# Another order of the SBUF buffers in a three-layer graph convolution in split float32

## Chip, cores and metric

One core of one Trainium2 chip. The metric is the device time of one execution, in microseconds (us). Times are medians over several executions.

## The reference

16 graphs, each with 512 nodes, 256 features and a weighted adjacency matrix of 512 x 512. Three layers, a residual and a layer norm:

```python
def _gcn_layer(x, adj, W, b):
    support = jnp.einsum('bnf,fh->bnh', x, W)
    return jnp.einsum('bnm,bmh->bnh', adj, support) + b
x1 = jax.nn.relu(_gcn_layer(x, adj, W1, b1))
x2 = jax.nn.relu(_gcn_layer(x1, adj, W2, b2))
out = _layernorm(x + _gcn_layer(x2, adj, W3, b3), axis=-1)
```

x is (16, 512, 256), adj (16, 512, 512), each W (256, 256), each b (256,), all float32. The layer norm subtracts the mean over the features and divides by sqrt(var + 1e-5).

## The kernel before

Every matrix is kept as a sum of two float32r tensors, `hi` (a rounded copy) and `lo` (what is left), and every product is made of three passes, hi x hi, hi x lo and lo x hi, all added in one bank of PSUM (`three_passes`, lines 288 to 292). Every matmul takes 128 x 128 stationary elements and streams 256 or 512 columns of the moving operand. Each has a weight load of its own in the trace (PEld rows).

One graph is six products, 156 matmuls in all. A name without suffix stands for `hi` and `lo`:

- `aggregate` (lines 313 to 337): ax^T = x^T adj^T. Stationary `x_hi`, `x_lo`, moving `adjT`, 24 matmuls of 512 columns into `acc_a`.
- `hidden2` (373 to 381): h2^T from stationary `s2` and moving `adjT`, 24 matmuls of 512 columns into `acc_b`.
- `dense1` (339 to 349): h1^T from stationary `w` and moving `axT`, 12 matmuls of 512 columns into `acc_c`.
- `support3` and `support2` (351 to 371): s3 and s2 from stationary `h2T` or `h1T` and moving `w`, 24 matmuls of 256 columns each, into `acc_a` and `acc_b`.
- `output` (388 to 399): the third layer from stationary `adjT` and moving `s3`, 48 matmuls of 256 columns into `acc_c`.

TensorE works on two graphs at a time. One step of its loop (`step`, lines 417 to 423) is `aggregate` of the next graph, `hidden2` of this one, `dense1` of the next, `support3` of this one, `support2` of the next, `output` of this one. So the results of a product are taken out of PSUM while TensorE is on the other graph's product. ScalarE writes each `hi` from PSUM to SBUF (lines 469, 476, 485; for h1 and h2 it first adds the bias and applies relu in place, line 482). VectorE subtracts it from the bank and writes `lo` (lines 560 and 571), turns the adjacency (554), makes `x_hi` (598), adds the residual and makes the layer norm (600 to 652). GpSimd makes `x_lo` (240), adds b3 to `x_rows` (247) and computes the inverse root (255). SP's queue loads `adj_raw` and `x_rows` three graphs ahead and stores `y`. Graph 0 and the last two graphs have code of their own before and behind the loop; the first two adjacencies are turned by TensorE (lines 299 and 309), with `adj_raw` as one operand and the identity `ident` as the other. The order on each engine is that of the program, with semaphores between them.

The SBUF buffers are allocated one behind another, in the order in which they are written down (lines 79 to 113). As the kernel before is built, each begins where the last one ends, rounded up to a multiple of 32 bytes. In bytes of each partition: `ident` is at 16512, `w_raw` at 18048, `adjT_hi` of the first slot at 65152, `x_rows` at 114304, `x_hi` at 126592, `h1T_hi` at 142976, `h2T_hi` at 151168, `s2_hi` at 159360, `s3_hi` at 167552, `y` at 175744, `b1_col` at 188032, `b2_col` at 188064, `minus_half` at 188096. All buffers up to `b1_col` have a size that is a multiple of 512 bytes and begin at a multiple of 128 bytes. Slices that a matmul takes are shifted by multiples of 512 bytes.

Of the kernel before, what the change touches and what calls it, by code (L numbers as in the profile page):

```python
# [34 lines left out]
P = 128  # L35
SLOTS = 3
# [10 lines left out]
F32R = mybir.dt.float32r  # L47


def gcn_resnorm(nc, x, adj, W1, b1, W2, b2, W3, b3, out):  # L50
    B, N, F = x.shape
    MT = N // P
    FT = F // P
# [14 lines left out]
    with ExitStack() as ctx:  # L68
        def sb(name, shape, dt=F32):
            return ctx.enter_context(nc.sbuf_tensor(name, shape, dt))  # L70
# [15 lines left out]
        adjT_hi = [sb(f"adjT_hi{s}", [P, MT, N], F32R) for s in range(SLOTS)]  # L86
        adjT_lo = [sb(f"adjT_lo{s}", [P, MT, N], F32R) for s in range(SLOTS)]
        x_rows = [sb(f"x_rows{s}", [P, MT, F]) for s in range(SLOTS)]
        x_hi = sb("x_hi", [P, MT, F], F32R)
        x_lo = sb("x_lo", [P, MT, F], F32R)  # L90
        axT_hi = sb("axT_hi", [P, FT, N], F32R)
        axT_lo = sb("axT_lo", [P, FT, N], F32R)
        h1T_hi = sb("h1T_hi", [P, FT, N], F32R)
        h1T_lo = sb("h1T_lo", [P, FT, N], F32R)
        h2T_hi = sb("h2T_hi", [P, FT, N], F32R)
        h2T_lo = sb("h2T_lo", [P, FT, N], F32R)
        s2_hi = sb("s2_hi", [P, MT, F], F32R)
        s2_lo = sb("s2_lo", [P, MT, F], F32R)
        s3_hi = sb("s3_hi", [P, MT, F], F32R)
        s3_lo = sb("s3_lo", [P, MT, F], F32R)  # L100
        y = [sb(f"y{s}", [P, MT, F]) for s in range(SLOTS)]
        b1_col = sb("b1_col", [P, FT])
        b2_col = sb("b2_col", [P, FT])
        minus_half = sb("minus_half", [P, PER_BANK])
        stats = sb("stats", [P, MT, 6])
        mean_sum = sb("mean_sum", [P, MT])
# [632 lines left out]
```

## Time and profile before

| | |
|---|---|
| median of 3 runs | 423.35 us (423.25 to 424.02) |
| the profiled execution | 423.42 us, of which the span of the instructions 421.6 |
| TensorE busy | 410.4 us, 97% of the span, 2533 matmuls |
| VectorE, ScalarE, GpSimd busy | 308.6, 173.7, 102.6 us |
| mean granted TensorE clock | 0.995 |
| HBM | 26.48 MB read, 8.39 MB written |

The span is the time from the first to the last instruction of the program. Busy time is the sum of an engine's instructions with overlaps counted once. A matmul is drawn from its start to a modelled end which lies within the next one's time, so the pace of TensorE is read from one start to the next. The granted clock is the share of full speed that TensorE was given.

### The profile page before, as it was taken

The numbers are of one execution on the slowest core, as the hardware profiler recorded it, in microseconds if no ns is written. First come the engines' busy times: TensorE is split into PE (matmuls) and PEld (weight loads), VectorE is DVE, ScalarE is ACT, GpSimd is POOL, SyncE is SP. The second block draws the span as 40 slices with busy tenths as digits, with TensorE's granted clock in tenths as the row PEclk, the third lists the DMA queues.
The fourth block names the chain that finished last, engine by engine and source line by source line (L and its number), as shares of the span: only waits on it lengthen the run. The fifth ranks groups of instructions, "written<-read, shape, count | busy, mean of one in ns | idle before, by whom it ended". The sixth has DMA issues, their size and how long they took to land.

```text
span 421.6 us, 6953 instructions
## 1 busy us (share of the span) xinstructions
PE 410.4 (97%) x2533; PEld 368.9 (88%) x2533; DVE 308.6 (73%) x653; ACT 173.7 (41%) x292; POOL 102.6 (24%) x76
## 2 busy tenths in 40 slices
PE   7899999999999999999999999999999999999993
PEld 4789989898898989989898898989989898998993
DVE  3645877959688695977959687795977869685556
ACT  3626263352625516163352625426163451625230
POOL 3042212323023232212323122232302223121022
PEclk9999999999999999999999999999999999999997
DMA  7784063170714517053260804417062361101003
GB/s 231 214 160 71 1 143 58 52 147 25 155 19 117 82 50 149 9 141 50 76 123 25 171 3 123 76 50 149 25 143 33 101 101 42 57 2 50 2 2 100
DMA packets 135805, 35.06 MB, mean 83 GB/s; under 512 B 117104, under 2 KB 134768, under 8 KB 135792
## 3 DMA queue, kind: packets, MB, share of 16 engines
q1 hardware_dynamic: 135648, 34.74, 37.0%
q8 instruction: 9, 0.15, 0.1%
q10 hardware_dynamic: 144, 0.13, 0.1%
q14 instruction: 4, 0.03, 0.0%
HBM read 26.48 MB, written 8.39 MB: 83 GB/s over the span
## 4 chain that ended last, share of the span: by engine, by line
PE 92%; DVE 2%; DMA 2%; SPq 1%; issue 1%; POOL 1%; ACT 0%; DVEq 0%; POOLq 0%
PE acc_b L290 10%; PE acc_b L292 10%; PE acc_b L291 10%; PE acc_c L290 10%; PE acc_c L292 10%; PE acc_c L291 10%; PE acc_a L292 5%; PE acc_a L291 5%; PE acc_a L290 5%; PE acc_a L328 5%; PE acc_a L329 5%; PE acc_a L332 5%; DMA adj_raw<-in_adj 2%; DVE y L652 1%; POOL x_lo L240 1%
## 5 line engine op out<-in xcount | busy, mean ns | idle before, releaser
L240 POOL TENSOR_TENSOR x_lo<-x_rows,x_hi 128x1024 fp32r<-128x1024 f32 x15 | 36.2, 2413 | 160.9 <-DVE x_hi L598 150.4
L290 PE MATMUL acc_c<-s_hi,adjT_hi 128*128 128x256 f32 x248 | 70.2, 283 | 0.1
L291 PE MATMUL acc_c<-s_lo,adjT_hi 128*128 128x256 f32 x248 | 70.2, 283 | 0.0
L292 PE MATMUL acc_c<-s_hi,adjT_lo 128*128 128x256 f32 x248 | 70.2, 283 | 0.0
L476 ACT ACTIVATE axT_hi<-acc_a 128x512 fp32r<-128x512 f32 x32 | 19.2, 599 | 106.6 <-PE acc_a L292 105.4
L255 POOL TENSOR_TENSOR rstd<-var_eps,minus_half 128x2 f32<-128x2 f32 (+1 forms) x34 | 24.8, 730 | 148.2 <-DVE var_eps L626 143.9
L469 ACT ACTIVATE adjT_hi<-turned 128x512 fp32r<-128x512 f32 x62 | 36.6, 598 | 55.9 <-DVE turned L554 50.1
L652 DVE TENSOR_SCALAR y<-y,mean,rstd 128x256 f32<-128x256 f32 x60 | 50.8, 888 | 4.7 <-POOL rstd L255 4.7
L290 PE MATMUL acc_b<-adjT_hi,s_hi 128*128 128x512 f32 x128 | 49.8, 389 | 0.0
L291 PE MATMUL acc_b<-adjT_lo,s_hi 128*128 128x512 f32 x128 | 49.8, 389 | 0.0
L292 PE MATMUL acc_b<-adjT_hi,s_lo 128*128 128x512 f32 x128 | 49.8, 389 | 0.0
L290 PEld LDWEIGHTS acc_c<-s_hi,adjT_hi 128*128 128x128 f32 x248 | 47.6, 192 | 0.3 <-issue 0.3
L291 PEld LDWEIGHTS acc_c<-s_lo,adjT_hi 128*128 128x128 f32 x248 | 47.6, 192 | 0.0
L292 PEld LDWEIGHTS acc_c<-s_hi,adjT_lo 128*128 128x128 f32 x248 | 47.6, 192 | 0.0
L571 DVE TENSOR_TENSOR h2T_lo<-acc_b,h2T_hi 128x512 fp32r<-128x512 f32 x32 | 22.1, 691 | 28.5 <-ACT h2T_hi L485 28.5
L560 DVE TENSOR_TENSOR adjT_lo<-turned,adjT_hi 128x512 fp32r<-128x512 f32 x62 | 40.0, 685 | 2.8 <-ACT adjT_hi L469 0.8
L571 DVE TENSOR_TENSOR s_lo<-acc_b,s_hi 128x512 fp32r<-128x512 f32 x32 | 20.6, 686 | 25.4 <-ACT s_hi L476 25.4
L328 PE MATMUL acc_a<-adjT_hi,x_hi 128*128 128x512 f32 x96 | 37.7, 392 | 1.2 <-POOL x_lo L274 1.0
L247 POOL TENSOR_TENSOR x_rows<-x_rows,b_rows 128x1024 f32<-128x1024 f32 x16 | 38.2, 2389 | 0.0
L571 DVE TENSOR_TENSOR h1T_lo<-acc_c,h1T_hi 128x512 fp32r<-128x512 f32 x32 | 22.1, 691 | 21.4 <-ACT h1T_hi L485 21.4
L329 PE MATMUL acc_a<-adjT_hi,x_lo 128*128 128x512 f32 x96 | 37.6, 391 | 0.0
L290 PE MATMUL acc_b<-w_hi,h1T_hi 128*128 128x256 f32 x128 | 36.4, 285 | 0.4 <-DVE h1T_lo L571 0.4
(83 smaller groups left out, 968.8 us busy)
## 6 DMA issues: line engine op xcount, KB each, us to landing
adj_raw<-in_adj SPq DMA_DIRECT2D x60, 256.0 KB, 4.5
out_y<-y SPq DMA_DIRECT2D x31, 256.0 KB, 2.2
x_rows<-in_x SPq DMA_DIRECT2D x15, 512.0 KB, 3.6
adj_raw<-in_adj SPq DMA_DIRECT2D x1, 1024.0 KB, 7.7
w_raw<-in_W SPq DMA_DIRECT2D x3, 256.0 KB, 4.4
x_rows<-in_x SPq DMA_DIRECT2D x4, 128.0 KB, 4.1
b_rows<-in_b SPq DMA_DIRECT2D x1, 512.0 KB, 12.7
out_y<-y SPq DMA_DIRECT2D x1, 128.0 KB, 2.1
```

The source lines that it names most:

```text
L240: nc.gpsimd.tensor_tensor(x_lo[:], x_rows[s][:], x_hi[:].bitcast(F32), ALU.subtract).then_inc(x_lo_ready, 1)
L247: nc.gpsimd.tensor_tensor(x_rows[s][:], x_rows[s][:], b3_rows[:], ALU.add).then_inc(x_biased, 1)
L255: nc.gpsimd.tensor_tensor(rstd[:, mine], var_eps[:, mine], minus_half[:, :len(tiles)], ALU.pow).then_inc(rstd_ready, 1)
L290: nc.tensor.matmul(acc, st_hi, mv_hi, start=start, stop=False)
L291: nc.tensor.matmul(acc, st_hi, mv_lo, start=False, stop=False)
L292: return nc.tensor.matmul(acc, st_lo, mv_hi, start=False, stop=stop)
L328: nc.tensor.matmul(acc[:], hi, adjT_hi[s][:, k], start=k == 0, stop=False)
L329: nc.tensor.matmul(acc[:], lo, adjT_hi[s][:, k], start=False, stop=False)
L469: nc.scalar.activation(adjT_hi[u % SLOTS][:, k], source[:], ACT.Copy).then_inc(adjT_hi_ready, 1)
L560: nc.vector.tensor_tensor(adjT_lo[s][:, k], source[:], adjT_hi[s][:, k].bitcast(F32), ALU.subtract).then_inc(adjT_lo_ready, 1)
L571: nc.vector.tensor_tensor(lo[half], acc[half][:], hi[half].bitcast(F32), ALU.subtract).then_inc(lo_ready, 1)
L652: last = nc.vector.tensor_scalar(y[s][:, n], y[s][:, n], mean[:, n:n + 1], rstd[:, n:n + 1], ALU.subtract, ALU.mult)
```

## The change

The lines that allocate `y`, `b1_col`, `h2T_hi`, `h2T_lo`, `s2_hi`, `s2_lo` and `b2_col` move ahead of `x_hi`. Shapes, types and all instructions stay as they are. The order behind `x_rows` becomes: `y`, `b1_col` (8 bytes), `h2T`, `s2`, `b2_col` (8 bytes), `x_hi`, `x_lo`, `axT`, `h1T`, `s3`, `minus_half`.

```diff
--- before.py
+++ after.py
@@ -86,21 +86,21 @@
         adjT_hi = [sb(f"adjT_hi{s}", [P, MT, N], F32R) for s in range(SLOTS)]
         adjT_lo = [sb(f"adjT_lo{s}", [P, MT, N], F32R) for s in range(SLOTS)]
         x_rows = [sb(f"x_rows{s}", [P, MT, F]) for s in range(SLOTS)]
+        y = [sb(f"y{s}", [P, MT, F]) for s in range(SLOTS)]
+        b1_col = sb("b1_col", [P, FT])
+        h2T_hi = sb("h2T_hi", [P, FT, N], F32R)
+        h2T_lo = sb("h2T_lo", [P, FT, N], F32R)
+        s2_hi = sb("s2_hi", [P, MT, F], F32R)
+        s2_lo = sb("s2_lo", [P, MT, F], F32R)
+        b2_col = sb("b2_col", [P, FT])
         x_hi = sb("x_hi", [P, MT, F], F32R)
         x_lo = sb("x_lo", [P, MT, F], F32R)
         axT_hi = sb("axT_hi", [P, FT, N], F32R)
         axT_lo = sb("axT_lo", [P, FT, N], F32R)
         h1T_hi = sb("h1T_hi", [P, FT, N], F32R)
         h1T_lo = sb("h1T_lo", [P, FT, N], F32R)
-        h2T_hi = sb("h2T_hi", [P, FT, N], F32R)
-        h2T_lo = sb("h2T_lo", [P, FT, N], F32R)
-        s2_hi = sb("s2_hi", [P, MT, F], F32R)
-        s2_lo = sb("s2_lo", [P, MT, F], F32R)
         s3_hi = sb("s3_hi", [P, MT, F], F32R)
         s3_lo = sb("s3_lo", [P, MT, F], F32R)
-        y = [sb(f"y{s}", [P, MT, F]) for s in range(SLOTS)]
-        b1_col = sb("b1_col", [P, FT])
-        b2_col = sb("b2_col", [P, FT])
         minus_half = sb("minus_half", [P, PER_BANK])
         stats = sb("stats", [P, MT, 6])
         mean_sum = sb("mean_sum", [P, MT])
```

## Rows read from the trace of the kernel before

**Rows 1.** The page: span, busy time of each engine, granted clock by slices, chain.

```profile
span 421.6 us, 6953 instructions
PE 410.4 (97%) x2533; PEld 368.9 (88%) x2533; DVE 308.6 (73%) x653; ACT 173.7 (41%) x292; POOL 102.6 (24%) x76
...
PEclk9999999999999999999999999999999999999997
...
PE 92%; DVE 2%; DMA 2%; SPq 1%; issue 1%; POOL 1%; ACT 0%; DVEq 0%; POOLq 0%
PE acc_b L290 10%; PE acc_b L292 10%; PE acc_b L291 10%; PE acc_c L290 10%; PE acc_c L292 10%; PE acc_c L291 10%; PE acc_a L292 5%; PE acc_a L291 5%; PE acc_a L290 5%; PE acc_a L328 5%; PE acc_a L329 5%; PE acc_a L332 5%; DMA adj_raw<-in_adj 2%; DVE y L652 1%; POOL x_lo L240 1%
```

**Rows 2.** Busy time by stretches of one graph each: length, busy (instructions), clock, DMA.

```profile
core 0: us, PE busy (x) PEld busy (x) DVE busy (x) ACT busy (x) POOL busy (x), PEclk, DMA share, GB/s
199.47:224.61 25.14, 25.14 (x159) 22.78 (x158) 19.57 (x42) 10.69 (x18) 6.28 (x4) 1.00 0.40 83
224.61:249.75 25.14, 25.14 (x159) 22.78 (x158) 19.58 (x42) 10.68 (x18) 6.28 (x4) 1.00 0.39 83
249.75:274.89 25.14, 25.14 (x159) 22.78 (x158) 19.57 (x42) 10.69 (x18) 6.28 (x4) 1.00 0.40 83
```

**Rows 3.** Timeline, TensorE in `hidden2`: start us, us, instruction.

```profile
204.93 0.39 PE L290 MATMUL acc_b<-adjT_hi,s_hi 128*128 128x512 f32 x1
205.16 0.39 PE L291 MATMUL acc_b<-adjT_lo,s_hi 128*128 128x512 f32 x1
...
210.15 0.39 PE L292 MATMUL acc_b<-adjT_hi,s_lo 128*128 128x512 f32 x1
210.37 0.39 PE L290 MATMUL acc_c<-axT_hi,w_hi 128*128 128x512 f32 x1
```

**Rows 4.** Timeline, TensorE from `support3` to the next graph's first matmul.

```profile
212.87 0.39 PE L292 MATMUL acc_c<-axT_hi,w_lo 128*128 128x512 f32 x1
213.09 0.28 PE L290 MATMUL acc_a<-w_hi,h2T_hi 128*128 128x256 f32 x1
213.21 0.28 PE L291 MATMUL acc_a<-w_lo,h2T_hi 128*128 128x256 f32 x1
213.32 0.28 PE L292 MATMUL acc_a<-w_hi,h2T_lo 128*128 128x256 f32 x1
213.44 0.28 PE L290 MATMUL acc_a<-w_hi,h2T_hi 128*128 128x256 f32 x1
...
224.48 0.28 PE L292 MATMUL acc_c<-s_hi,adjT_lo 128*128 128x256 f32 x1
224.60 0.40 PE L328 MATMUL acc_a<-adjT_hi,x_hi 128*128 128x512 f32 x1
```

**Rows 5.** Timeline, weight loads and matmuls of the prologue: transposes, and behind a stall.

```profile
18.21 1.02 PEld L309 LDWEIGHTS turned<-ident,adj_raw 128*128 128x128 f32 x8
...
18.45 1.03 PE L309 MATMUL turned<-ident,adj_raw 128*128 128x128 f32 x8
19.34 0.39 PE L290 MATMUL acc_b<-w_hi,h1T_hi 128*128 128x256 f32 x1
...
20.71 0.39 PE L290 MATMUL acc_b<-w_hi,h1T_hi 128*128 128x256 f32 x1 [0.39 <-DVE h1T_lo L571]
20.94 0.28 PE L291 MATMUL acc_b<-w_lo,h1T_hi 128*128 128x256 f32 x1
...
21.41 0.28 PE L292 MATMUL acc_b<-w_hi,h1T_lo 128*128 128x256 f32 x1
```

**Rows 6.** Timeline, TensorE: the matmuls of `aggregate` behind its first.

```profile
224.84 0.40 PE L329 MATMUL acc_a<-adjT_hi,x_lo 128*128 128x512 f32 x1
...
225.53 0.62 PE L332 MATMUL acc_a<-adjT_lo,x_hi 128*128 128x512 f32 x2
225.99 0.39 PE L328 MATMUL acc_a<-adjT_hi,x_hi 128*128 128x512 f32 x1
```

**Rows 7.** Busy time by stretches of 12 matmuls in `output`.

```profile
219.30:220.50 1.20, 1.20 (x12) 1.20 (x11) 1.19 (x2) 0.47 (x1) 0.00 (x0) 1.00 0.00 0
221.30:222.50 1.20, 1.20 (x12) 1.20 (x12) 1.13 (x2) 1.16 (x2) 0.00 (x0) 1.00 0.00 0
...
223.10:224.30 1.20, 1.20 (x12) 1.20 (x12) 1.17 (x4) 0.00 (x0) 0.00 (x0) 1.00 0.00 0
```

**Rows 8.** Timeline, other engines on the moved buffers in the same graph.

```profile
211.26 0.60 ACT L485 ACTIVATE h2T_hi<-acc_b 128x512 fp32r<-128x512 f32 x1
...
211.90 0.69 DVE L571 TENSOR_TENSOR h2T_lo<-acc_b,h2T_hi 128x512 fp32r<-128x512 f32 x1 [0.94 <-ACT h2T_hi L485]
214.62 0.69 DVE L571 TENSOR_TENSOR h1T_lo<-acc_c,h1T_hi 128x512 fp32r<-128x512 f32 x1 [0.67 <-ACT h1T_hi L485]
216.44 1.29 DVE L571 TENSOR_TENSOR s_lo<-acc_a,s_hi 128x512 fp32r<-128x512 f32 x2 [0.53 <-ACT s_hi L476]
...
215.99 2.42 POOL L240 TENSOR_TENSOR x_lo<-x_rows,x_hi 128x1024 fp32r<-128x1024 f32 x1 [10.47 <-DVE x_hi L598]
```

**Rows 9.** Timeline, end of the kernel.

```profile
414.90 0.28 PE L292 MATMUL acc_c<-s_hi,adjT_lo 128*128 128x256 f32 x1
...
417.43 1.38 DVE L652 TENSOR_SCALAR y<-y,mean_var,rstd 128x256 f32<-128x256 f32 x4
417.57 0.67 POOL L255 TENSOR_TENSOR rstd<-var_eps,minus_half 128x1 f32<-128x1 f32 x1 [0.65 <-DVE var_eps L642]
418.23 0.88 SPq L194 DMA_DIRECT2D out_y<-y  x2
418.84 0.38 ACTq L544 DMA_DIRECT2D out_y<-y  x1
```

## The prediction

> **What bounds the kernel now.** I read the page first: of a span of 421.6 us TensorE is busy for 97%, and in the chain that ended last it holds 92%, nearly all of it matmuls of lines 290 to 332 [rows 1]. The change touches no instruction, so the next question is what one graph costs. The busy time by stretches shows three graphs in a row at 25.14 us each, with TensorE busy for all of it at granted clock 1.00, VectorE for 19.6 us, ScalarE for 10.7 and GpSimd for 6.3 [rows 2]. By the code a graph holds 156 matmuls: 60 with 512 columns (24 in `aggregate`, 24 in `hidden2`, 12 in `dense1`) and 96 with 256 columns (24 in each `support`, 48 in `output`). Each loads its own weights.
>
> Busy time hides the pace, since a matmul is drawn longer than its turn, so I read start against start. In `hidden2` 24 matmuls go from 204.93 to 210.37: 5.44 / 24 = 0.2267 us each [rows 3]. From the second matmul of `support3` (213.21) to the next graph's first (224.60) there are 95, 11.39 / 95 = 0.1199 us each [rows 4]. At 2.4 GHz, the level that clock 1.00 stands for, 512 columns stream in 213.3 ns and 256 in 106.7. So both sizes carry the same surcharge: 226.7 - 213.3 = 13.4 ns and 119.9 - 106.7 = 13.2 ns. Check: 60 x 226.7 + 96 x 119.9 = 25.11 us of the 25.14. The surcharge is 156 x 13.3 = 2.07 us a graph, 2496 x 13.3 = 33.2 us in 16 graphs. It goes with the matmul and not with its columns, so it could come from the weight load beside it, which is the same for both sizes. That is the only pool of time that this change can reach.
>
> **The change part by part.** It removes, adds and moves no instruction, wait or DMA, on SP's and GpSimd's queues too; only addresses change. In the kernel before, as built, `x_hi` begins at byte 126592 of each partition, `h2T_hi` at 151168, and all operands of matmuls are 0 modulo 128. `b1_col` stands at 188032 and `minus_half`, two bias columns behind, at 188096, so a bias column of 8 bytes takes up 32. After the change `h2T` and `s2` therefore lie at remainder 32 and `x_hi`, `x_lo`, `axT`, `h1T`, `s3` at 64; `adjT`, `w`, `x_rows` and `y` stay at 0. Each of the six products has one operand at 0 and the other at 32 (`hidden2`, `support3`) or 64 (the four others). The steps:
>
> 1. TensorE's two reads, weights and moving operand. No row shows two operands at different remainders, so the price has to be bounded. *Best end*: the surcharge goes. The eight transposes from 18.45 us, also a weight load each, take 0.89 / 8 = 0.111 us, and their loads 0.11 apiece [rows 5]. So 256 columns may come down to 0.109 or so, 11 ns less; taking 11 ns for 512 columns as well, 2496 x 11 = 27.5 us. *Worst end*: the reads now disturb each other more. The slowest paced matmuls without a wait are the first of `aggregate`: six go from 224.60 to 225.99, 1.39 us against 6 x 0.2267 = 1.36, 5 ns more each [rows 4, 6]; 2496 x 5 = 12.5 us lost. I take 0. The reason is the row nearest to a conflict in memory: through `output` 12 matmuls fit each 1.20 us with VectorE busy 1.19 and ScalarE 0.47, with 1.13 and 1.16, and with 1.17 and 0.00 [rows 7]. VectorE and ScalarE then read or write SBUF at addresses that run through every remainder, against TensorE's reads, and the count does not move; the 95 matmuls over all of it average the same 0.1199 [rows 4]. A memory that made readers wait by their address would show there. The same holds over DMA: the pace of all three graphs is one number with 0.40 of DMA time beside it [rows 2].
>
> The SBUF page of the Trainium skill (SBUF — State Buffer, Who interferes with whom) states that TensorE has one read port for the moving operand and one for weights, independent, and that TensorE waits on nobody. By that the sum is 0. The page TensorE: Matmul & The Clock Gate (Wait — 56ns, not 53.3ns?) puts the warm pace at N / 2.4 + 2.5 ns; this trace disagrees, with 13.3 in the place of 2.5, and if the change brought TensorE to that figure the gain would be 2496 x 10.8 = 27.0 us.
>
> 2. VectorE, ScalarE and GpSimd. They write the moved buffers and read them back: 0.69 us a `h2T_lo`, `h1T_lo` or half of `s_lo`, 0.60 an `h2T_hi`, 2.42 for `x_lo` [rows 8]. Priced at nothing, as all remainders stay multiples of 32 bytes. If they did get slower, the cover is this: `h2T_lo` ends at 212.59 and its second half is wanted 6 matmuls into `support3`, at about 213.81; `h1T_lo` ends at 215.31, wanted 6 into `support2`, about 216.68; `s_lo` for `output` ends at 217.73, wanted at 218.84; `x_lo` ends at 218.41, wanted at 224.60 [rows 4, 8]. That is 1.1 us or more each time, so an operation of 0.69 us could grow by half without cost. The same slack bears a faster TensorE: even with the whole surcharge gone the 12 matmuls of `dense1` or 24 of `support3` over those chains shrink by 0.13 to 0.27 us. So a gain on step 1 would be a gain in the span.
>
> 3. DMA. `adj_raw` and `x_rows` keep their addresses; `y`, `b1_col` and `b2_col` move by whole 32 bytes. Price 0. The end, from the last matmul at 414.90 us to 421.6, is VectorE's and GpSimd's work and a store [rows 9], and depends on none of the moved operands of products.
>
> Sum: 0. The profiled execution took 423.42 us, 421.6 of span and 1.8 around it; the median of the three runs, 423.35, is 0.07 below. I forecast 423.35. About 0.2%, 0.85 us, is what a measurement of this kernel can tell from no change; it is 0.34 ns per matmul.
>
> **Rivals.** *A, the change doesn't do what it says* (the bias columns don't shift what follows, or the allocator places by another rule): also 423.35. The addresses before speak against it. Chance 0.04.
>
> *B, the surcharge is a collision of the two reads at equal remainder.* For it: both streams start together on each matmul, always at remainder 0, and the surcharge is equal for 256 and 512 columns, as a collision with a weight load of constant size would be. Also for it, the surcharge is not rigid where the phase of the streams is another: the first three matmuls of `support3` go from 213.09 to 213.44, 0.117 each, and right behind a stall four go from 20.94 to 21.41, 0.1175 each, 2.4 ns less than 0.1199 [rows 4, 5]. Against it: rows 7. Its price: as behind the stall, 2496 x 2.4 = 6.0 us, 417.4; half the surcharge, 2496 x 6.65 = 16.6 us, 406.8; all that the transposes allow, 27.5 us, 395.9. As one number I take the middle one, 406.8. Chance 0.30.
>
> *C, slower: the new distance makes the streams collide.* The moving stream covers 256 columns, 1024 bytes, while the load covers 128 weights, 512 bytes, so starting 64 bytes apart one may run into the other where today they start side by side. Its place is every paced matmul; its price 5 ns, as in the rows of `aggregate` [rows 4, 6], 12.5 us, 435.9. It decides from 0.34 ns per matmul. Against it rows 7 again. Chance 0.16.
>
> **How the numbers follow.** The forecast has 0.50, A 0.04, together 0.54 within 0.2%; B 0.30 faster, C 0.16 slower. The likeliest case alone would range from 422.5 to 424.2. For 8 in 10 the range has to reach into B: its chance lies spread from 395.9 to 422.5, and down to 404 it holds 0.21; up to 426 C adds 0.05. 0.54 + 0.21 + 0.05 = 0.80.
>
> **What would show it.** In the profile after, 24 matmuls of `hidden2` should again take 5.44 us, the 95 from `support3` on 11.39, and a graph 25.14. A graph of 24.1 (156 x 6.65 ns less) is B, one of 25.92 (156 x 5 ns more) is C. If `hidden2` and `support3` (32 bytes apart) changed otherwise than the rest (64 apart), the distance would matter, not only its being there. Slower rows for `h2T_lo` or `x_lo` with an unchanged graph would say that step 2 was wrong but covered. The forecast is wrong if the pace of either size moves by over 0.4 ns.

## The result

The changed kernel takes 425.8 us (median of 6 runs, 425.26 to 426.4), the kernel before 423.6 (6 runs); the ratio is 1.0048, interval 1.0037 to 1.0059. It is slower by half a per cent, outside what counts as no change here (0.2%) and inside the range, 404 to 426 us.

From the page after, with TensorE just as busy as before [rows 1]:

```profile
span 423.5 us, 6953 instructions
PE 412.2 (97%) x2533; PEld 365.7 (86%) x2533; DVE 309.1 (73%) x653; ACT 173.9 (41%) x292; POOL 102.4 (24%) x76
```

One graph, from the first matmul of `aggregate` to the next one, by stretches (columns as in [rows 2]; 1.00 is the granted clock, 0.39 the DMA share):

```profile
200.30:225.56 25.26, 25.26 (x159) 22.58 (x157) 19.60 (x42) 10.69 (x18) 6.26 (x4) 1.00 0.39 83
```

25.26 us against 25.14 [rows 2]. The loop has 14 full steps of this kind, 14 x 0.12 = 1.7 us of the 1.9 between the spans, 423.5 against 421.6; the rest falls to the two ends. The granted clock (1.00) and the DMA share (0.39 and 0.40) did not move. So the loss is in TensorE's pace. Where in the graph it is, the first matmul of each product shows (timeline; in order `aggregate`, `hidden2`, `dense1`, `support3`, `support2`, `output`, next graph; before: [rows 3, 4, 6]):

```profile
200.30 0.40 PE L328 MATMUL acc_a<-adjT_hi,x_hi 128*128 128x512 f32 x1
...
205.90 0.40 PE L290 MATMUL acc_b<-adjT_hi,s_hi 128*128 128x512 f32 x1
...
211.50 0.40 PE L290 MATMUL acc_c<-axT_hi,w_hi 128*128 128x512 f32 x1
...
214.25 0.28 PE L290 MATMUL acc_a<-w_hi,h2T_hi 128*128 128x256 f32 x1
...
217.08 0.28 PE L290 MATMUL acc_b<-w_hi,h1T_hi 128*128 128x256 f32 x1
...
219.91 0.28 PE L290 MATMUL acc_c<-s_hi,adjT_hi 128*128 128x256 f32 x1
...
225.56 0.40 PE L328 MATMUL acc_a<-adjT_hi,x_hi 128*128 128x512 f32 x1
```

`hidden2` takes 5.60 us where it took 5.44: 233.3 ns a matmul, 6.7 more. The 96 matmuls of 256 columns from 214.25 to 225.56 take 11.31 us, 117.8 ns each, where they took 119.9. So the longer matmuls lost and the shorter ones gained: a loss of 0.32 us a graph and a gain of 0.20. Worked out from all starts between 50 and 350 us (mean ns from start to start, here and in the table at the end; the last column is the length of one graph in us):

| | aggregate | hidden2 | dense1 | support3 | support2 | output | graph us |
|---|---|---|---|---|---|---|---|
| before | 227.8 | 226.7 | 226.7 | 119.7 | 120.0 | 120.0 | 25.14 |
| after | 233.2 | 233.4 | 229.5 | 117.9 | 117.9 | 117.7 | 25.26 |

The operations of the other engines kept their lengths [rows 8]:

```profile
213.02 0.69 DVE L571 TENSOR_TENSOR h2T_lo<-acc_b,h2T_hi 128x512 fp32r<-128x512 f32 x1 [1.09 <-ACT h2T_hi L485]
...
215.77 0.69 DVE L571 TENSOR_TENSOR h1T_lo<-acc_c,h1T_hi 128x512 fp32r<-128x512 f32 x1 [0.69 <-ACT h1T_hi L485]
...
217.14 2.40 POOL L240 TENSOR_TENSOR x_lo<-x_rows,x_hi 128x1024 fp32r<-128x1024 f32 x1 [10.66 <-DVE x_hi L598]
```

### The profile page after: what moved, and what is told of

Its sections match the earlier page's. It is cut to its first block, busy times and chain, and to the rows that moved or that the text cites. A ratio compares the mean times of both kernels' runs of the same rounds, so it can differ in the third digit from the quotient of the medians.

```text
span 423.5 us, 6953 instructions
## 1 busy us (share of the span) xinstructions
PE 412.2 (97%) x2533; PEld 365.7 (86%) x2533; DVE 309.1 (73%) x653; ACT 173.9 (41%) x292; POOL 102.4 (24%) x76
## 4 chain that ended last, share of the span: by engine, by line
PE 92%; DVE 2%; DMA 2%; SPq 1%; issue 1%; POOL 1%; ACT 0%; DVEq 0%; POOLq 0%
PE acc_b L290 10%; PE acc_b L292 10%; PE acc_b L291 10%; PE acc_c L292 10%; PE acc_c L290 10%; PE acc_c L291 10%; PE acc_a L291 5%; PE acc_a L290 5%; PE acc_a L292 5%; PE acc_a L329 5%; PE acc_a L328 5%; PE acc_a L332 5%; DMA adj_raw<-in_adj 2%; DVE y L652 1%; POOL x_lo L240 1%
## 5 line engine op out<-in xcount | busy, mean ns | idle before, releaser
L290 PE MATMUL acc_c<-s_hi,adjT_hi 128*128 128x256 f32 x248 | 69.3, 279 | 0.2 <-DVE s_lo L571 0.2
L291 PE MATMUL acc_c<-s_lo,adjT_hi 128*128 128x256 f32 x248 | 69.2, 279 | 0.0
L290 PEld LDWEIGHTS acc_c<-s_hi,adjT_hi 128*128 128x128 f32 x248 | 46.4, 187 | 0.4 <-issue 0.3
L291 PEld LDWEIGHTS acc_c<-s_lo,adjT_hi 128*128 128x128 f32 x248 | 46.6, 188 | 0.0
L292 PEld LDWEIGHTS acc_c<-s_hi,adjT_lo 128*128 128x128 f32 x248 | 46.6, 188 | 0.0
L554 DVE STREAM_TRANSPOSE turned<-adj_raw 128x512 f32<-128x512 f32 x56 | 36.6, 699 | 0.0
```

Of the source, the lines that this page charges most:

```text
L290: nc.tensor.matmul(acc, st_hi, mv_hi, start=start, stop=False)
L291: nc.tensor.matmul(acc, st_hi, mv_lo, start=False, stop=False)
L292: return nc.tensor.matmul(acc, st_lo, mv_hi, start=False, stop=stop)
L554: nc.vector.transpose(turned[k % 2][:], adj_raw[s][:, k]).then_inc(squares_turned, 1)
```

## The experiments

Below, a distance is how many bytes the weights start past the moving operand, modulo 256. It has a sign: in the changed kernel it is 64 in `aggregate` and `support2` and 32 in `hidden2` and `support3`, but 192 in `dense1` and `output`, where the moving operand (`axT`, `s3`) is the one that lies 64 bytes further. Most of the expectations count without the sign, the first one modulo 128, and call these two 64 as well.

Two theories stood against each other: T1, each product's pace is set by the distance of its two operands; and T4, the pace hangs on what ran before, and addresses only tip it. Rivals were that each operand's own place counts (T2) or merely equal against unequal (T3).

**both32**: everything moved together.

```diff
+        pad = sb("pad", [P, 8])
         ident = sb("ident", [P, P])
```

> One 32-byte pad ahead of all buffers: every operand, w and adjT too, lies at remainder 32, so the two operands of each product are at equal remainders again, only not at 0. Theory T1 (the pace of a product is set by the distance of its two operands modulo 128): as before, ratio to the kernel before 1.000 +- 0.002, 512-column matmuls every 226.7 ns, 256-column every 120.0. Rival T2 (the remainder of each operand by itself matters, not the distance): moves like the change, ratio 1.003 to 1.008, or some other way, with paces other than 226.7 and 120.0.

Ratio 1.0001 (0.9992 to 1.0011). `hidden2`, then the 96 matmuls of 256 columns:

```profile
205.73 0.39 PE L291 MATMUL acc_b<-adjT_hi,s_hi 128*128 128x512 f32 x1
...
211.17 0.39 PE L291 MATMUL acc_c<-axT_hi,w_hi 128*128 128x512 f32 x1
...
213.89 0.28 PE L291 MATMUL acc_a<-w_hi,h2T_hi 128*128 128x256 f32 x1
...
225.40 0.40 PE L329 MATMUL acc_a<-adjT_hi,x_hi 128*128 128x512 f32 x1
```

5.44 us and 11.51 us as before. Moved together by 32 bytes the operands keep their pace: T2 falls.

**all32 and all64**: one pad of 8 or 16 words ahead of `x_hi` (a word is 4 bytes; the edit of all64 is shown). Four products are then at distance 32 or 64, `dense1` and `output` at 224 or 192.

```diff
+        pad = sb("pad", [P, 16])
         x_hi = sb("x_hi", [P, MT, F], F32R)
```

> One 32-byte pad ahead of x_hi: all of x, axT, h1T, h2T, s2, s3 at remainder 32, w and adjT at 0. In the changed kernel the products at distance 32 took 233.3 ns (hidden2, 512 columns) and 117.9 (support3, 256), those at 64 took 234 (aggregate), 230 (dense1), 117.6 (support2, output). T1 by distance: hidden2 and support3 stay at 233.3 and 117.9; the other four now take what a distance of 32 gives, so 233 and 118 again if 32 and 64 bytes act alike: ratio 1.004 to 1.006. Rival T3 (only equal or unequal counts): exactly the same, 1.005. If the amount of the distance matters, the paces of aggregate and support2 differ from those in the changed kernel by over 1 ns.

> One 64-byte pad ahead of x_hi: all six products at distance 64. T1: aggregate 234, dense1 230, support2 and output 117.6 as in the changed kernel; hidden2 and support3 as a product at 64 has it, 233 to 234 and 117.6: ratio 1.005. Rival T3 the same, 1.005. Theory T4 (the pace hangs on what ran before, the order of starts of the two streams, and addresses only tip it): some product changes its pace though its own distance did not.

all32 gave 1.0046 (1.003 to 1.0063), as expected. Its `dense1` took 233.1 ns and its `output` 116.5, where the changed kernel had 229.5 and 117.7: not only unequal operands count, but by how much, which speaks against T3. all64 gave 0.9969 (0.996 to 0.9979), faster, against the expectation. Its timeline shows two graphs that differ, with the same code and addresses (starts of `support3`, `support2`, `output`, next graph, twice):

```profile
212.94 0.28 PE L291 MATMUL acc_a<-w_hi,h2T_hi 128*128 128x256 f32 x1
...
215.68 0.28 PE L291 MATMUL acc_b<-w_hi,h1T_hi 128*128 128x256 f32 x1
...
218.40 0.28 PE L291 MATMUL acc_c<-s_hi,adjT_hi 128*128 128x256 f32 x1
...
223.84 0.39 PE L329 MATMUL acc_a<-adjT_hi,x_hi 128*128 128x512 f32 x1
...
237.80 0.28 PE L291 MATMUL acc_a<-w_hi,h2T_hi 128*128 128x256 f32 x1
...
240.62 0.28 PE L291 MATMUL acc_b<-w_hi,h1T_hi 128*128 128x256 f32 x1
...
243.45 0.28 PE L291 MATMUL acc_c<-s_hi,adjT_hi 128*128 128x256 f32 x1
...
249.10 0.40 PE L329 MATMUL acc_a<-adjT_hi,x_hi 128*128 128x512 f32 x1
```

The three products of 256 columns take 2.74, 2.72 and 5.44 us in one graph and 2.82, 2.83 and 5.65 in the next: about 113.3 ns a matmul or 117.8, by turns. The changed kernel had the slow pace all the time in `support2` and `output`, at the same distances of 64 and 192. That is T4, on top of a distance that does count. Two such paces at one distance are called modes below, and the stream that ran just before is the entry.

**probe_map and probe_map2**: the pace by itself. Series of 40 matmuls, each behind a short wait, weights shifted against the moving operand.

```python
mm = nc.tensor.matmul(acc[i % 2][:, :cols], st[word][:, so + P * (k % 4):so + P * (k % 4) + P],
                      mv[:, mo + 512 * (k % 2):mo + 512 * (k % 2) + cols], start=True, stop=True)
```

> Leaves the whole computation out: it copies x to the output and beside that runs 21 series of 40 matmuls, each behind a short wait of TensorE, first one to warm the clock, then 512 columns and 256 columns with the weights at 0, 16, 32, 48, 64, 80, 96, 112, 128 and 256 bytes past a multiple of 512 and the moving operand at a multiple of 512. T1: at 0, 128 and 256 bytes 226.7 and 120.0 ns; at 32 and 64 bytes 233 and 118. If the surcharge were a collision of the two reads that a distance can avoid, some distance gives under 216 or 110. T4: the series settle after a few matmuls into one pace whatever the distance, or into several by turns.

> Leaves the computation out as the first map did; weights at 144, 160, 176, 192, 208, 224, 240, 4 and 8 bytes past the moving operand, then the moving operand 64 bytes past the weights, then both shifted by 64, for 512 and 256 columns. If only the distance modulo 256 counts: the moving operand ahead by 64 gives what weights at 192 give, and both shifted gives 226.7 and 120.0. If the memory is told apart in units of 16 bytes, 4 and 8 bytes give what 0 gives.

Whole series in the timeline (start, length; the names say the distance in bytes: 0, 64, 128, 256 for 512 columns, then for 256 columns):

```profile
25.06 9.36 PE L129 MATMUL acc<-mv,st_zero 128*128 128x512 f32 x40 [0.27 <-ACT small L119]
...
64.29 9.60 PE L129 MATMUL acc<-mv,st_sixtyfour 128*128 128x512 f32 x40 [0.27 <-ACT small L119]
...
103.73 9.59 PE L129 MATMUL acc<-mv,st_hundredtwentyeight 128*128 128x512 f32 x40 [0.27 <-ACT small L119]
...
113.59 9.36 PE L129 MATMUL acc<-mv,st_twohundredfiftysix 128*128 128x512 f32 x40 [0.27 <-ACT small L119]
...
123.22 5.05 PE L129 MATMUL acc<-mv,st_zero 128*128 128x256 f32 x40 [0.27 <-ACT small L119]
...
144.31 4.82 PE L129 MATMUL acc<-mv,st_sixtyfour 128*128 128x256 f32 x40 [0.27 <-ACT small L119]
...
165.23 5.01 PE L129 MATMUL acc<-mv,st_hundredtwentyeight 128*128 128x256 f32 x40 [0.27 <-ACT small L119]
...
170.50 5.05 PE L129 MATMUL acc<-mv,st_twohundredfiftysix 128*128 128x256 f32 x40 [0.27 <-ACT small L119]
```

Then from probe_map2, 192 bytes, the moving operand 64 bytes further, and both operands 64 bytes further:

```profile
54.16 9.44 PE L131 MATMUL acc<-mv,st_oneninetytwo 128*128 128x512 f32 x40 [0.27 <-ACT small L121]
...
112.83 9.45 PE L131 MATMUL acc<-mv,st_movedbysixtyfour 128*128 128x512 f32 x40 [0.27 <-ACT small L121]
...
122.54 9.36 PE L131 MATMUL acc<-mv,st_bothbysixtyfour 128*128 128x512 f32 x40 [0.27 <-ACT small L121]
...
148.07 4.98 PE L131 MATMUL acc<-mv,st_oneninetytwo 128*128 128x256 f32 x40 [0.27 <-ACT small L121]
...
179.53 4.97 PE L131 MATMUL acc<-mv,st_movedbysixtyfour 128*128 128x256 f32 x40 [0.27 <-ACT small L121]
...
184.77 5.05 PE L131 MATMUL acc<-mv,st_bothbysixtyfour 128*128 128x256 f32 x40 [0.27 <-ACT small L121]
```

A series is 39 turns and one drawn matmul, so 9.36 against 9.60 us is 6 ns a turn, the unsettled start included. Means once the pace has settled: 512 columns, 226.7 ns at 0 and 256 bytes and nothing lower anywhere (228.3 at 240, 228.9 at 192, 233.2 at 64, 233.5 at 128); 256 columns, 120.0 at 0 and 256, 113.3 at 64, 115.6 at 8, 116.6 to 120.1 at the others. So 128 bytes is not 0: the period seen is 256. The moving operand 64 bytes further gives what 192 gives (9.45 and 9.44 us; 4.97 and 4.98), both shifted gives what 0 gives. 4 and 8 bytes differ from 0, so the step is finer than 16 bytes. No distance brought 512 columns under 226.7 or 256 under 113.3.

With the sign kept, the map accounts for five of the six products of the changed kernel within 0.6 ns: 233.2 in `aggregate` (map at 64: 233.2), 229.5 in `dense1` (192: 228.9), 117.7 in `output` (192: 117.8), and `hidden2` and `support3` at 32 bytes, 233.4 and 117.9 (map: 233.4 and 118.2). Only `support2` differs, 117.9 where the map has 113.3 at 64. For all32, `dense1` is within 0.2 ns of the map at 224 (233.3), `output` is 1.3 ns below it (117.8).

**probe_turns**: what runs before, and bfloat16.

> Leaves the computation out too. Series of 24 matmuls of 256 columns at distance 64, each right behind another series without a wait: 12 to 15 matmuls of 512 columns at distance 0, 12 and 13 at 64, 12 and 13 of 256 columns at 0 and at 32; then bfloat16 series of 512 and 256 columns at 0, 32, 64 and 128 bytes. T1: always 113.3 within some 5 matmuls. T4: 113.3 or 117.7 according to what ran before. For bfloat16, if the surcharge belongs to the float32r weight load: under 5 ns over 213.3 and 106.7 at every distance.

Five of its series, 24 matmuls each: 256 columns at 64 bytes behind 12 and behind 13 matmuls of 512 columns at 64, and behind 12 of 256 columns at 32; bfloat16 with 512 columns (at 64 bytes) and with 256 (at 0):

```profile
50.57 2.99 PE L142 MATMUL acc<-mv,st_shifted 128*128 128x256 f32 x24
...
56.96 2.89 PE L142 MATMUL acc<-mv,st_shifted 128*128 128x256 f32 x24
...
71.31 2.88 PE L142 MATMUL acc<-mv,st_shifted 128*128 128x256 f32 x24
...
89.54 5.35 PE L142 MATMUL acc<-mv_bf,st_bfone 128*128 128x512 bf16 x24 [0.27 <-ACT small L130]
...
106.41 2.79 PE L142 MATMUL acc<-mv_bf,st_bftwo 128*128 128x256 bf16 x24 [0.27 <-ACT small L130]
```

One matmul more in front decides between 117.8 and 113.3 ns. Behind 512 columns at distance 0 it was 117.8 for 12, 13, 14 and 15, behind 256 columns at 0 also 117.8, and behind 256 columns at 32 it was 113.3, for 12 and 13 alike. So 64 bytes has two modes, and `support2` in the changed kernel was in the slow one. Its own entry, 256 columns at 32, gave the fast mode in this probe, so the kind of entry alone does not tell the mode. bfloat16 takes (5.35 - 0.39) / 23 = 215.7 ns and 109.2 at each distance tried, which by the slices was 0, 64, 128 and 256 bytes and not what the expectation says. So of the 13.3 ns of surcharge 11 go with float32r operands, which have twice the bytes, weights and moving operand alike; no run separates the two. The 2.4 left agree with the 2.5 that the Trainium skill gives (TensorE: Matmul & The Clock Gate, Wait — 56ns, not 53.3ns?).

**only512 and gain_part**: the two sides of the change apart. In only512 h1T, h2T and s3 move ahead of `x_hi` with a pad of 16 words between, so that x, axT and s2 lie 64 bytes further and the products of 256 columns stay at 0; gain_part (below) keeps the change's places for h2T (32), h1T and s3 (64) and leaves x, axT, s2 at 0.

```diff
         s2_lo = sb("s2_lo", [P, MT, F], F32R)
+        pad = sb("pad", [P, 8])
+        h2T_hi = sb("h2T_hi", [P, FT, N], F32R)
...
+        pad_h = sb("pad_h", [P, 8])
+        h1T_hi = sb("h1T_hi", [P, FT, N], F32R)
...
```

> The reverse: x, axT and s2 at distance 64, h1T, h2T and s3 at 0. By the product, T1: 48 x 233.3 + 12 x 230 + 96 x 120 = 25.48 us a graph, 0.34 us or 16 x 0.34 = 5.4 us more than before, ratio 1.013. If the loss of the 512-column products in the changed kernel came from the 256-column ones before them and not from their own distance, ratio under 1.005.

> One part of the change alone: h2T at 32, h1T and s3 at 64 as in the change, but x, axT and s2 stay at distance 0. If the change is the sum of a loss in the 512-column products and a gain in the 256-column ones: the first three at 226.7, the last three at 117.7 to 118, graph 24.92 us, 0.22 less than before, 3.5 us in all, ratio 0.992. If the 256-column products were quicker in the changed kernel only for what the 512-column ones left them: 120 and 1.000.

only512: 1.0122 (1.0105 to 1.0139), as expected, with `aggregate` and `hidden2` at 233 and 256 columns at 120.0 as before. The loss stands by itself. gain_part: 0.9832 (0.9816 to 0.9848), twice the gain that was expected. Starts of `support3`, `support2`, `output` and the next graph:

```profile
235.24 0.28 PE L292 MATMUL acc_a<-w_hi,h2T_hi 128*128 128x256 f32 x1
...
238.08 0.28 PE L292 MATMUL acc_b<-w_hi,h1T_hi 128*128 128x256 f32 x1
...
240.80 0.28 PE L292 MATMUL acc_c<-s_hi,adjT_hi 128*128 128x256 f32 x1
...
246.24 0.39 PE L330 MATMUL acc_a<-adjT_hi,x_hi 128*128 128x512 f32 x1
```

`support3` takes 2.84 us as in the changed kernel, but `support2` and `output` 2.72 and 5.44, the fast mode, where the changed kernel had 2.83 and 5.65 at the same distances. The parts do not add: 0.34 us lost and 0.51 gained by themselves would make -0.17 a graph, together they made +0.12. `support2` was entered from `support3` at 32 bytes in both kernels, at 118.2 ns here and 117.9 there, and yet took the fast mode here and the slow one there.

**mix64, mix192, h192**: the 512-column products at 0 and the others away from it. In mix64 `support3` and `support2` are at 64 and `output` at 192, in mix192 all three at 192, in h192 `support3` and `support2` alone, with a pad of 48 words behind s3. mix64 is

```diff
         s2_lo = sb("s2_lo", [P, MT, F], F32R)
+        pad = sb("pad", [P, 16])
+        h1T_hi = sb("h1T_hi", [P, FT, N], F32R)
...
```

and mix192 has s3 behind that pad and h1T, h2T behind a second one of 32 words.

> x, axT and s2 left at the remainder of adjT and w (the three products with 512 columns at distance 0), h1T, h2T and s3 64 bytes further (the three with 256 columns at distance 64). T1 with the map (512 columns: 226.7 at 0, 233 elsewhere; 256 columns: 113.3 at 64, 120 at 0): graph 60 x 226.7 + 96 x 113.3 = 24.48 us, 16 x 0.66 = 10.6 us less than before, ratio 0.975. T4 (at distance 64 the series has two modes, 113.3 and 117.7, and what runs before picks one): if entered from distance 0 it stays in the slow one, graph 24.9 us, ratio 0.991; by turns 0.983.

> As mix64, but with the distance of the 256-column products turned round: h1T and h2T 192 bytes past w, s3 64 past adjT, so that the weights lie 192 bytes past the moving operand (modulo 256) in support3, support2 and output. By the fine map a stream that comes from 512 columns at distance 0 goes into the mode of 113.3 ns there at once. Graph 60 x 226.7 + 96 x 113.3 = 24.48 us, plus some 0.03 for the way back: 0.63 us less than before, 10 us in 16 graphs, about 413.5 us, ratio 0.976. If the mode isn't held in the kernel (other buffers for hi and lo, waits between): 117.8, ratio 0.993 like mix64.

> Only h1T and h2T moved, by 192 bytes; s3 stays at distance 0. If each product's pace is its own: support3 and support2 113.3, output 120.0 again after a few matmuls, the 512-column products 226.7: graph 24.82 us, 0.32 less than before, 5.1 us in all, ratio 0.988. If the mode is carried over from one product to the next against the distance, output is under 118.

0.9932 (0.9914 to 0.995; T4 had 0.991, T1 0.975), 0.9922 (0.9908 to 0.9936) and 0.9955 (0.994 to 0.997), all in the slow mode of 117.7 to 117.9; in h192 `output` went back to 119.8, so the mode is not carried to distance 0. mix192 and h192 missed (0.976 and 0.988 expected): the fine map (probe_fine, below) had entered 192 bytes from a stream of 512 columns that had not settled, with 236, 228 and 233 ns in its last turns; behind 16 settled ones the same distance took 117.8 (probe_entry, below).

**probe_fine and probe_entry**: which distances have one mode. All series follow each other without a wait.

```python
RUNS = [("warm", 0, 512, 24, True)] + [
    run for d in range(64)
    for run in (("even", 0, 512, 10, False), ("shifted", d, 256, 20, False))]
```

> Leaves the computation out. One stream without waits: 10 matmuls of 512 columns at distance 0, then 20 of 256 columns with the weights d bytes past the moving operand, for d = 0, 4, 8 ... 252. The entry is that of support3 in mix64, so at 64 bytes the slow mode, 117.8. If the two modes belong to 64 bytes alone, every other distance gives the pace of the maps (120.0 at 0, 115.6 at 8, 118.2 at 32, 116.6 at 208); if the entry counts there too, they differ. Open: whether some distance gives 113 to 114 from this entry; then the kernel with its 256-column products there takes 60 x 226.7 + 96 x 113.5 = 24.5 us a graph.

> Leaves the computation out. 24 matmuls of 256 columns at distances of 8, 12, 28, 64, 76, 88, 180, 192 and 208 bytes, each right behind four kinds of stream: 16 of 512 columns at 0, 16 of 256 at 0, 16 of 256 at 32, 13 of 512 at 64. If 64 and 192 bytes have two stable modes, they give 117.7 or 113.3 by the entry. If 76, 88 and 180 have the fast one alone, they end in 113.3 from all four. If 8 bytes has one mode only, 115.6 from all four.

In the fine map 76, 88, 180 and 192 bytes came to 113.3 ns; 0 was 120.0 and the worst, 204, 123.3. Series of 24 from probe_entry, two at 64 bytes and two at 76, each time behind 512 columns at 0 and behind 512 at 64:

```profile
84.84 2.99 PE L114 MATMUL acc<-mv,st_shifted 128*128 128x256 f32 x24
...
100.17 2.90 PE L114 MATMUL acc<-mv,st_shifted 128*128 128x256 f32 x24
...
106.55 2.90 PE L114 MATMUL acc<-mv,st_shifted 128*128 128x256 f32 x24
...
121.57 2.89 PE L114 MATMUL acc<-mv,st_shifted 128*128 128x256 f32 x24
```

At 64: 2.99 and 2.90 us (2.99 behind 256 columns at 0 or 32, where probe_turns had 2.88 behind those at 32), so two modes. At 76: 2.90 or less from all four entries. 88, 180 and 192 have two as well, which for 88 and 180 was not expected; 8 (115.6), 12, 28 and 208 (116.7) had one.

**mix76 and mix76s**: h1T and h2T at 76; s3 such that `output` is at 180, or at 76.

```diff
-        h1T_hi = sb("h1T_hi", [P, FT, N], F32R)
+        h1T_hi = sb("h1T_hi", [P, FT * N + 64], F32R)[:, 19:19 + FT * N].rearrange("p (t n) -> p t n", t=FT)
...
```

> h1T, h2T and s3 start 76 bytes past w and adjT (support at distance 76, output at -76, which is 180 modulo 256), the rest stays at 0. In the fine map both 76 and 180 came to 113.3 within 4 matmuls. If they have this mode alone: graph 60 x 226.7 + 96 x 113.3 = 24.5 us, 10 us less in all, ratio 0.976. If they too have a slow mode for this entry, 117 to 119: ratio 0.992 to 0.998.

> As mix76, but s3 starts 180 bytes past adjT, so that the weights of output too lie 76 bytes past the moving operand (modulo 256). By the series of entries 76 has one mode from all four entries, 180 has a slow one behind 256 columns, and output in mix76 took 117.2. Output should come to 113.3: graph 60 x 226.7 + 96 x 113.4 = 24.49 us, 0.65 less than before, 10.4 us in 16 graphs, ratio 0.975 to 0.977. If the slow output of mix76 had another reason than the distance: 24.7 us again, ratio 0.984.

0.9842 (0.9823 to 0.986) and 0.9891 (0.9875 to 0.9908), both short of the 0.976 that the distance alone gave. `support3` 113.9 and `support2` 113.3 in both, as expected; `output` missed, with 117.2 and 120.1. In mix76s, starts of `support2`, `output`, next graph:

```profile
213.82 0.28 PE L290 MATMUL acc_b<-w_hi,h1T_hi 128*128 128x256 f32 x1
...
216.54 0.28 PE L290 MATMUL acc_c<-s_hi,adjT_hi 128*128 128x256 f32 x1
...
222.30 0.40 PE L328 MATMUL acc_a<-adjT_hi,x_hi 128*128 128x512 f32 x1
```

2.72, then 5.76 us for 48: the distance of 76 did not do for `output` what it did for `support2`. One difference is that here the moving operand, s3, lies off a multiple of 16 bytes.

**best_a and best_b**: s3 64 bytes further, a multiple of 16 again, so `output` at 192; h2T as in mix76; h1T behind the pad, at 64 (best_a), or as in mix76, at 76 (best_b, whose edit is shown).

```diff
+        pad = sb("pad", [P, 16])
         s3_hi = sb("s3_hi", [P, MT, F], F32R)
```

> mix76s missed: output stayed at 120.1 at a distance of 76, with its moving operand s3 off a multiple of 16 bytes (180), while support3 and support2, with the weights off by 12 bytes and the moving operand at a multiple of 16, ran at 113.9 and 113.3. gain_part had support2 and output at 113.4 with multiples of 16 alone. So here h2T at 76, h1T and s3 at 64, the rest at 0. If it is the place of the moving operand within 16 bytes that spoils the fast mode: support3 113.9, support2 and output 113.3 to 113.4, graph 24.50 us, 0.64 less than before, ratio 0.976. If the entry from support3 at 76 picks the slow mode at 64: 117.8 in support2 and output, graph 24.8, ratio 0.987.

> As best_a with h1T at 76 too. support3 and support2 as in mix76, 113.9 and 113.3. Output at -64 behind a stream at 76: 113.4 gives 24.50 us and 0.976; the slow mode 117.8 gives 24.71 and 0.984.

| | aggregate | hidden2 | dense1 | support3 | support2 | output | graph us | ratio |
|---|---|---|---|---|---|---|---|---|
| gain_part | 227.7 | 226.7 | 227.4 | 118.2 | 113.4 | 113.4 | 24.63 | 0.9832 |
| mix76s | 227.1 | 226.7 | 226.6 | 113.9 | 113.3 | 120.1 | 24.83 | 0.9891 |
| best_a | 227.7 | 226.7 | 226.6 | 113.9 | 113.3 | 113.4 | 24.52 | 0.9783 |
| best_b | 227.7 | 226.7 | 226.6 | 113.9 | 113.3 | 113.4 | 24.52 | 0.9780 |

best_b runs in 415.01 us (ratio interval 0.9763 to 0.9797; best_a 415.07, 0.9766 to 0.9801), faster than both kernels of the study by the placing of buffers alone. Its graph, starts of `aggregate`, `hidden2`, `support3`, `output` and the next graph:

```profile
220.03 0.39 PE L329 MATMUL acc_a<-adjT_hi,x_hi 128*128 128x512 f32 x1
...
225.49 0.39 PE L291 MATMUL acc_b<-adjT_hi,s_hi 128*128 128x512 f32 x1
...
233.65 0.28 PE L291 MATMUL acc_a<-w_hi,h2T_hi 128*128 128x256 f32 x1
...
239.10 0.28 PE L291 MATMUL acc_c<-s_hi,adjT_hi 128*128 128x256 f32 x1
...
244.54 0.39 PE L329 MATMUL acc_a<-adjT_hi,x_hi 128*128 128x512 f32 x1
```

## Why the prediction was wrong

- **Step 1 failed, where it took 0 for TensorE's two reads.** The runs showed 6.7 ns more in each matmul of `hidden2`, 5.4 in `aggregate` and 2.8 in `dense1`, and 1.8 to 2.3 less in the 96 matmuls of 256 columns. The step read the steady pace beside busy VectorE and ScalarE [rows 7] as proof that TensorE's reads are not held up by addresses. Those rows are right, but speak of other engines. What counts is how TensorE's own weights lie to its own moving operand: both32 moved the two together and changed nothing, the maps moved one and changed the pace. No row of before varied that. In float32r the same instructions take 226.7 or 233 ns, and 113.3 to 120 ns, by address. The Trainium skill (SBUF — State Buffer, Who interferes with whom) states that the two read ports are independent and that TensorE waits on nobody; to take from it that the sum is 0 does not agree with these numbers.
- **The bounds.** The worst end was too narrow for one matmul: 5 ns was allowed, 6.7 measured for `hidden2`. Over a whole graph it held, as only 60 of 156 matmuls lost. The best end held, 11 ns allowed and 6.7 measured at best (120.0 to 113.3). Both signs occurred at once, by size of the matmul, and nearly cancelled, so that the time inside the range is luck and no merit of the mechanism. B had the right sign for 256 columns, C for 512; no rival had both, and none had modes.
- **The rows that spoke for B** were the hint that the pace is not rigid. 117 ns at the start of `support3` and behind a stall [rows 4, 5] and 232 in the first matmuls of `aggregate` [rows 6] are what a stream does before it settles: the series of 512 columns at distance 0 has 236, 228, 233, 230 behind its first turn and is at 227 from then on.
- **The chances.** 0.54 on no change rested on that one reading; the forecast of 423.35 missed the 425.8 by 2.45 us, 0.6%. The way it went, slower, had 0.16.
- **Steps 2 and 3 held.** 0.69 us a `lo`, 2.40 for `x_lo`, and the gains of best_a and best_b came through: 14 full steps x 0.62 us = 8.7, the spans differ by 421.6 - 413.0 = 8.6. The slack carried a faster TensorE as said.
- **The point of decision**, 0.4 ns of pace, and the hint that 32 and 64 bytes might differ were the right things to look at. Modulo 128 was the wrong unit: 128 bytes behave unlike 0. And a distance without its sign was the wrong measure: `dense1`, with the moving operand 64 bytes further, lost 2.8 ns where `aggregate`, with the weights 64 bytes further, lost 5.4 (in the map 2.2 and 6.5).

Open: why the addresses matter. A collision of the two reads that repeats every 256 bytes would fit, but is argued only; no run separates the two streams. Open is what picks the mode. Open too is whether `output` in mix76s was slow through s3's place within 16 bytes or through a mode: best_a and best_b changed the distance with it. The map was made with one order of operands, and each of its series ran once.

## To carry over

Where a kernel's matmuls are all somewhat slower than their columns divided by the clock, compare starts with starts by size and product, and test the placing of the two operands with a pad: it costs some bytes of SBUF and was worth 2.2% here, while an order chosen without a map cost 0.5%. For float32r in this kernel, 512 columns ran best with both operands at equal remainders of 256 bytes; 256 columns ran best with the weights 64 or 76 bytes further (`support3` and `support2` in best_a and best_b) or with the moving operand 64 bytes further (`output`). That other engines did not slow TensorE said nothing about TensorE's own two reads, and a part tried alone need not add to the others when the pipeline has modes.

## What was not expected of the hardware

- The pace of float32r matmuls, each with its own weights, hangs on the distance of the two operands modulo 256 bytes, sign included: 226.7 to 234.2 ns for 512 columns, 113.3 to 123.3 for 256. bfloat16 showed nothing of it at the four distances tried (215.7 and 109.2).
- A stream can stay in one of two paces (113.3 or 117.8 at 64 bytes) for as long as it ran here, 24 matmuls in the probe, with one matmul more or less in front as the difference.
- Behind a short wait, a stream of 512 columns at distance 0 took some five matmuls to settle: 236, 228, 233, 230, then 227.
